# Position attention with unnormalised turned weights and heads spread by DMA, and low rank rows made on four groups of 32 output rows

### What is the reference?

```python
def _L0_cond2_ref(x, ada_emb, base_layer, w1, b1, w2, b2, ln_g, ln_b):
    ...
    ae = _layernorm(ada_emb, ln_g, ln_b)
    h = jax.nn.gelu(ae @ w1 + b1, approximate=False)
    xw = h @ w2 + b2                       # 32 x 4096
    x_a, x_b = jnp.split(xw, 2, axis=-1)
    x_a = x_a.reshape(b, d, RANK)
    x_b = x_b.reshape(b, d, RANK)
    layer = base_layer[None, :, :] + jnp.einsum('bdr,bkr->bdk', x_a, x_b)
    out = jnp.einsum('btc,bco->bto', x, layer)
    return x + out
...
def _L0_ffn_ref(hidden_states, ...):       # S = 32 sequences, B = 256 positions
    ...
    scores = jnp.einsum('bgqsd,bgtd->bgqst', qb, kb) * scale
    scores = jnp.where(causal, scores, jnp.finfo(scores.dtype).min)
    attn = jax.nn.softmax(scores, axis=-1)
    ao = jnp.einsum('bgqst,bgtd->bgqsd', attn, vb)
    ...
    h1 = hidden_states + proj
    ln2 = _layer_norm(h1, ln2_weight, ln2_bias)
    ...                                    # router, 8 experts
    return h1 + moe_out.reshape(S, B, H)
...
x = x + _L0_attn_ref(_L0_cond_ref(x, cond_1024, ...), ...)
x = x + _L0_ffn_ref(_L0_cond2_ref(x, cond_1024, ...), ...)
```

### What was edited?

In the opening, the product for `xw` writes four blocks of 512 columns to four groups of 32 output rows of one bank, so that a bank holds 128 rows; additions, copies and the low parts are then done on 128x512 instead of 32x512, twice instead of eight times. The product moves behind the value product of the first pipeline step, the order of the loads changes, and 32 small products are issued ahead of the first load's wait. The row sum that the opening stored (`total12`) is no longer made; the first attention's rows are stored instead.

In the position stage, the pipeline is one step shorter (`DEPTH`). The weights are turned before they are divided; the product with the values has the turned weights as its stationary operand and 68 moving columns of values, of which 4 add the weights up. VectorE takes the reciprocal of these sums and scales the 64 columns of output, and TensorE turns the result in sixteen 64x64 products. The spread keys and values of steps 2 to 31 are written by eight DMAs a step into tiles whose other parts stay zero. The residual is added on GpSimd instead of on TensorE, and the copies of ScalarE are made for two groups at once.

```diff
 G = T // TG
 U2 = 2
 I2 = G // U2
-DEPTH = 2
+DEPTH = 1
...
-            for name in ("cond", "gate", "query", "value", "bias"):
+            for name in ("first", "cond", "gate", "query", "value", "bias", "tables"):
                 load(name)
             pipeline(step, -2, -1)
-            for name in ("added", "layer0", "layer1", "layer2", "layer3", "tables", "base", "rest"):
+            for name in ("layer0", "added", "layer1", "base", "rest"):
                 load(name)
...
-                sp.wait_ge(xw_low_did, XW // 2 * (side + 1))
+                sp.wait_ge(xw_low_did, side + 1)
                 for k, part in enumerate(parts):
-                    sp.dma_start(pr.stacks[:, k * RANK:(k + 1) * RANK, side, :],
-                                 part[:, side * HALF:(side + 1) * HALF].bitcast(F32).rearrange("b (r n) -> b r n", r=RANK)
-                                 ).then_inc(stacked, 16)
+                    rows = pr.stacks[:, side, k * RANK:(k + 1) * RANK, :]
+                    sp.dma_start(rows.rearrange("b (q m) n -> q b (m n)", q=QUARTERS),
+                                 part[:, side * CHUNK:(side + 1) * CHUNK].bitcast(F32)).then_inc(stacked, 16)
...
-            wait_loads(pe, "gate")
+            pe.wait_ge(prepared, 1)
+            for _ in range(WARM):
+                t.matmul(ps[7][:, 0:P], pr.onesb[:], pr.onesb[:], start=True, stop=True)
+            wait_loads(pe, "first")
...
-            pe.wait_ge(*at("gelu"))
-            for i in range(XW):
-                if i == 1:
-                    pe.wait_ge(*at("route"))
-                if i % (XW // 4) == 0:
-                    wait_loads(pe, f"layer{i // (XW // 4)}")
-                if i >= 4:
-                    pe.wait_ge(xw_added, i - 3)
-                for ic in range(DC):
-                    ins = t.matmul(at_xw[i % 4][0:S, :], h2[:, ic, :], w2[:, ic, i * CHUNK:(i + 1) * CHUNK],
-                                   start=(ic == 0), stop=(ic == DC - 1))
-                ins.then_inc(pe_set, 1)
-
-            pe.wait_ge(xw_added, XW)
-            for b in range(RANK * DC):
-                ins = t.transpose(at_xwT[:, b * S:(b + 1) * S], xw[:, HALF + b * P:HALF + (b + 1) * P], pr.ident[0:S, 0:S])
-            ins.then_inc(folding, 1)
+
+            def stack_product():
+
+                pe.wait_ge(*at("gelu"))
+                pe.wait_ge(*at("route"))
+                for side in range(2):
+                    wait_loads(pe, f"layer{side}")
+                    for ic in range(DC):
+                        for q in range(QUARTERS):
+                            i = side * QUARTERS + q
+                            ins = t.matmul(at_xw[side][q * S:(q + 1) * S, :], h2[:, ic, :],
+                                           w2[:, ic, i * CHUNK:(i + 1) * CHUNK],
+                                           start=(ic == 0), stop=(ic == DC - 1), skip_group_check=True)
+                    ins.then_inc(pe_set, 1)
+
+            def stack_turns():
+
+                pe.wait_ge(xw_added, 2)
+                for b in range(CHUNK // P):
+                    ins = t.transpose(at_xwT[:, b * P:(b + 1) * P], xw[:, CHUNK + b * P:CHUNK + (b + 1) * P], pr.ident)
+                ins.then_inc(folding, 1)
...
+                if k == 0:
+                    wait_loads(dve, "added")
+                    for side in range(2):
+                        cols = slice(side * CHUNK, (side + 1) * CHUNK)
+                        dve.wait_ge(*at("xw_in", side))
+                        v.tensor_tensor(xw[:, cols], at_xw[side][:], b2[:, cols], ALU.add).then_inc(xw_added, 1)
...
-            for i in range(XW):
-                cols = slice(i * CHUNK, (i + 1) * CHUNK)
-                if i == 0:
-                    wait_loads(dve, "added")
-                dve.wait_ge(*at("xw_in", i))
-                v.tensor_tensor(xw[:, cols], at_xw[i % 4][0:S, :], b2[:, cols], ALU.add).then_inc(xw_added, 1)
-                if i > 0:
-                    low_part(i - 1)
-            low_part(XW - 1)
...
+            pipeline(step, 0, 1)
+            for side in range(2):
+                low_part(side)
...
+            def key_heads(j):
+                after(sp, pe_did["score"], j - 2, U2 - 1)
+                after(sp, pe_did["vT"], j - 2, U2 - 1)
+                for g in range(NKV):
+                    rows = slice(g * HD, (g + 1) * HD)
+                    sp.dma_start(kvd[j % 2][rows, :, g * TG * S:(g + 1) * TG * S],
+                                 pr.pairs[rows, j, U2 * DC * P:].rearrange("p (u n) -> p u n", u=U2)
+                                 ).then_inc(kv_in[j % 2], 16)
+                    rows = slice(KV1 + g * HD, KV1 + (g + 1) * HD)
+                    sp.dma_start(kvd[j % 2][rows].rearrange("p u n -> p (u n)").rearrange("p (m n) -> p m n", n=P)
+                                 [:, :, g * S:(g + 1) * S], pr.kv[rows, j]).then_inc(kv_in[j % 2], 16)
+
...
-                                        .broadcast_to([P, TG * NKV, S]), ALU.mult).then_inc(pool_did["soft"], 1)
+                    if k > 1:
+                        pool.wait_ge(stored, 16 * (k - 1))
+                    after(pool, dve_did["h1"], k - 1, U2 - 1)
+                    g.tensor_tensor(res[:], h1[:, :, 0:D], x12[(k - 1) % 2][:, :, 0:D], ALU.add
+                                    ).then_inc(pool_did["res"], 2)
...
-                if has(k):
-                    for u in places:
-                        after(pool, dve_did["rden"], k, u)
-                        g.tensor_tensor(pw[k % 2][u][:], pw[k % 2][u][:], den[:, u, :].unsqueeze(2)
-                                        .broadcast_to([P, TG * NKV, S]), ALU.mult).then_inc(pool_did["soft"], 1)
...
+                if has(k - 1):
+                    after(pe, act_did["ao"], k - 2, U2 - 1)
+                    for u in places:
+                        after(pe, dve_did["norm"], k - 1, u)
+                        for t in range(TG):
+                            for jp in range(2):
+                                rows = slice(jp * KV1, (jp + 1) * KV1)
+                                ins = t_.matmul(ps_v[1][rows].rearrange("p (u h t s) -> p u t h s", u=U2, h=2, t=TG)[:, u, t],
+                                                ao[rows, u, t * KV1:(t + 1) * KV1],
+                                                pr.cst[rows, C_ID + jp * KV1:C_ID + (jp + 1) * KV1]
+                                                .rearrange("p (h s) -> p h s", h=2), start=True, stop=True)
+                        ins.then_inc(pe_did["turn"], 1)
+                for u in places:
+                    if has(k):
+                        after(pe, act_did["exp"], k, u)
+                        if k > 0:
+                            after(pe, dve_did["norm"], k - 1, u)
+                        for t in range(TG):
+                            ins = t_.transpose(ps_w[u][:, t * P:(t + 1) * P],
+                                       pw[u][:, t * NKV:(t + 1) * NKV, :].rearrange("p g s -> p (g s)"), pr.ident)
+                        ins.then_inc(pe_did["wT"], 1)
+                    if has(k - 1):
+                        after(pe, act_did["ao"], k - 1, U2 - 1)
+                        after(pe, dve_did["h1"], k - 2, u)
+                        if u == 0:
+                            for m in chosen_at(k - 2):
+                                pe.wait_ge(rank_out, m + 1)
                         for h in range(2):
-                            ins = t_.matmul(ps_h[u][:, 0:WIDE], aoT[u][:, h].rearrange("p t s -> p (t s)"),
+                            ins = t_.matmul(ps_h[u][:, 0:WIDE],
+                                            aoT[:, u, h * TG * S:(h + 1) * TG * S],
                                             pr.wproj[:, h, :], start=(h == 0), stop=(h == 1), skip_group_check=True)
                         ins.then_inc(pe_did["h"], 1)
...
+                if has(k):
+                    after(pe, act_did["v"], k, U2 - 1)
+                    for u in places:
+                        after(pe, act_did["wT"], k, u)
                         for t in range(TG):
-                            ins = t_.transpose(ps_w[u][:, t * P:(t + 1) * P],
-                                       pw[(k - 1) % 2][u][:, t * NKV:(t + 1) * NKV, :].rearrange("p g s -> p (g s)"),
-                                       pr.ident)
-                        ins.then_inc(pe_did["wT"], 1)
-                if k == I2 + 2:
-                    layer1(0, range(0, 1))
-                if k == 1:
-                    pe.wait_ge(values_blank, 2 * U2)
-                if has(k - 1):
-                    for u in places:
-                        after(pe, act_did["wT"], k - 1, u)
-                        after(pe, act_did["v"], k - 1, u)
-                        for t in range(TG):
-                            ins = t_.matmul(ps_w[u][:, t * P:(t + 1) * P], vb[(k - 1) % 2][u][:, t, :],
-                                            pwT[u][:, t].rearrange("p j s -> p (j s)"), start=True, stop=True)
```

(192 more changed lines are left out.)

296 lines of the change are left out of this document (140 added, 156 removed).

### What did one profiled run look like?

How to read it: one execution, slowest core, us unless ns; L and a number is a source line. 1 busy time by engine, 2 the same in 40 slices (tenths; PEclk the granted TensorE clock), 3 DMA queues, 4 the chain that set the end, 5 groups by cost and what they waited for, 6 DMA issues and landing times.

```text
span 1151.4 us, 25041 instructions
## 1 busy us (share of the span) xinstructions
PE 1086.0 (94%) x8034; PEld 995.3 (86%) x8036; DVE 919.8 (80%) x2311; ACT 811.8 (71%) x1840; POOL 550.9 (48%) x504
## 2 busy tenths in 40 slices
PE   6899999999999889999999998899999999999995
PEld 4699999999999678888787776788999999999995
DVE  6767877877776569999999987998777777778772
ACT  2467776777776569888888887766757777777761
POOL 0021221212212223378887776488865646655556
PEclk9999999999999879999999999899999999999998
DMA  8532443533521203245445476478787878776754
GB/s 305 121 100 97 149 124 116 156 116 115 156 78 60 76 29 101 85 150 164 151 146 160 152 213 225 115 200 222 183 194 192 202 192 206 187 189 163 196 125 58
DMA packets 119019, 171.82 MB, mean 149 GB/s; under 512 B 14508, under 2 KB 90188, under 8 KB 118860
## 3 DMA queue, kind: packets, MB, share of 16 engines
q1 hardware_dynamic: 92300, 136.00, 37.7%
q0 software_dynamic: 26592, 34.24, 16.0%
HBM read 104.04 MB, written 67.97 MB: 149 GB/s over the span
## 4 chain that ended last, share of the span: by engine, by line
PE 33%; DVE 14%; issue 8%; ACT 4%; POOL 3%; DMA 3%; POOLq 0%; SPq 0%; ACTq 0%; DVEq 0%
PE gh L184 4%; PE gh L183 4%; PE gh L182 4%; PE gw L1547 3%; POOL out_rows L1465 2%; PE gw L182 2%; PE gw L183 2%; PE gw L184 2%; PE gv L184 2%; PE gv L182 2%; PE gv L183 2%; DVE gden L1976 2%; DMA out_rows<-y,row 2%; PE gs L1513 2%; PE gs L190 1%
## 5 line engine op out<-in xcount | busy, mean ns | idle before, releaser
L1465 POOL DMA_INDIRECT out_rows<-y,row x142 | 240.0, 1690 | 154.6 <-DVE y L2119 80.2
L182 PE MATMUL gh<-w2h,hh 128*128 128x256 f32 x568 | 161.8, 285 | 3.5 <-issue 2.6
L184 PE MATMUL gh<-w2h,hl 128*128 128x256 f32 x568 | 161.6, 285 | 0.0
L183 PE MATMUL gh<-w2l,hh 128*128 128x256 f32 x568 | 161.6, 285 | 0.0
L1659 ACT ACTIVATE xh<-gs,ln 128x512 fp32r<-128x512 f32 (+1 forms) x78 | 53.4, 736 | 112.0 <-PE gs L190 112.0
L1435 POOL DMA_INDIRECT slot_rows<-kept,slot x104 | 108.3, 1041 | 28.8 <-issue 28.8
L182 PEld LDWEIGHTS gh<-w2h,hh 128*128 128x128 f32 x568 | 109.8, 193 | 5.1 <-issue 4.0
L183 PEld LDWEIGHTS gh<-w2l,hh 128*128 128x128 f32 x568 | 109.8, 193 | 1.1
L184 PEld LDWEIGHTS gh<-w2h,hl 128*128 128x128 f32 x568 | 109.7, 193 | 0.0
L941 POOL TENSOR_TENSOR layer_low<-whole,layer_high 128x528 fp32r<-128x528 f32 x32 | 41.7, 1327 | 127.9 <-ACT layer_high L859 127.9
L2012 DVE TENSOR_TENSOR hl<-h,hh 128x512 fp32r<-128x512 f32 (+1 forms) x156 | 91.3, 636 | 6.9 <-ACT h L1680 4.8
(11 more groups left out here) (392 smaller groups left out, 3891.3 us busy)
## 6 DMA issues: line engine op xcount, KB each, us to landing
w1e<-in_moe_w SPq DMA_DIRECT2D x39, 512.0 KB, 6.1
w2e<-in_moe_w SPq DMA_DIRECT2D x39, 512.0 KB
xr<-slot_rows SPq DMA_DIRECT2D x32, 532.0 KB, 5.7
xg<-x_rows SPq DMA_DIRECT2D x62, 260.0 KB, 2.9
x_rows<-x SPq DMA_DIRECT2D x32, 264.0 KB, 2.9
xT<-in_xT SPq DMA_DIRECT2D x32, 256.0 KB, 2.7
x<-in_x SPq DMA_DIRECT2D x32, 256.0 KB, 3.4
out_rows<-res SPq DMA_DIRECT2D x64, 128.0 KB, 2.4
```

The source lines that it names most:

```text
L182: nc.tensor.matmul(out, at_a(ah), at_b(bh), start=first, stop=False, skip_group_check=True)
L183: nc.tensor.matmul(out, at_a(ah), at_b(bl), start=False, stop=False, skip_group_check=True)
L184: return nc.tensor.matmul(out, at_a(al), at_b(bh), start=False, stop=last, skip_group_check=True)
L1465: g.indirect_dma_start(out=out, out_offset=bass.IndirectOffsetOnAxis(ap=row[m % NR][:, t:t + 1], axis=0), in_=y[m % 2][:, t, :], in_offset ...
```

### What were the times without the change?

| what | value |
|---|---|
| time, median of the runs | 1155.13 us |
| fastest run | 1151.75 us |
| span of the profiled execution, which is also its own time | 1151.4 us |
| TensorE busy | 1086.0 us (94%) |
| VectorE busy | 919.8 us (80%) |
| ScalarE busy | 811.8 us (71%) |
| GpSimd busy | 550.9 us (48%) |
| mean granted TensorE clock | 0.981 |
| position stage, about | 404 to 690 us |

### What did the forecast say?

VectorE was taken to bound the position steps, with TensorE the limit after the change. Gains of 8 us (opening), 5 us (steps) and 6 us (end) summed to 19 us, from 1155 to 1136 us, range 1112 to 1164 us.

### What happened to the run time?

The kernel now needs 3.0% more time.

The changed kernel takes 1185.55 us against 1153.44 us for the kernel before, run beside it: 1.030 times as long, 95% interval 1.026 to 1.034. One of the four runs of the kernel before took 1768.98 us; it stands in that median but not in the ratio, which is formed from the fast runs. The profiled execution's own time is 1187.7 us, with a span of 1185.9 us.

The account below looks back on a forecast made before the run.

Parts of the forecast that it names:

- The product on four row groups: Opening: TensorE's product for the low rank rows, 13.9 us, may overlap on four row groups and take 3.5 to 7 us.
- The trip through memory: Opening: rows go through memory only after the first pipeline step has begun, which can stall the second by some 3 us.
- The steps: Position stage: VectorE falls from 8.75 to about 6.7 us, TensorE becomes the limit; step 8.6 us, 5 us less over 32.
- the price of moving the residual from TensorE to GpSimd: Position steps: TensorE loses the residual product, 1.03 us per step; no cost on GpSimd was counted.
- The strongest way to the other side: Position steps: shorter pipeline makes one chain, step 9.7 us, 30 us over the stage, 1172 us; slower by over 2% 0.08.
- The end of the position pipeline: End of the position stage: one step less of drain saves about 6 us, since the experts start earlier.
- the sixteen small turns: Position steps: TensorE gains sixteen small turns, about 1.1 us per step.
- the products with the values: Position steps: 68 columns instead of 128 gain little; 32-column products still take 0.12 us each, against 0.13 us for 128.
- The 8 us of the opening: Opening: gain of 8 us from the overlapped product and fewer VectorE additions and low parts, against the stall for rows.

### Why was the prediction wrong?

The prediction was 19 us less, and 32 us more were measured, outside its range of 1112 to 1164 us. The causes were two, and each was shown by an edit that left the rest of the change in place: a store that used a fifth of the DMA engines' time in the opening, and an addition on GpSimd that held up VectorE in the steps. With the store written behind one dimension of 128 rows the kernel took 1172.1 us, with the addition made to wait for VectorE's shift 1161.2, with both 1153.6, as long as the kernel before (0.998, interval 0.995 to 1.001).

**The product on four row groups** was expected to take 3.5 to 7 us instead of 13.9. It took 3.64 us. This step was right, and it is not what decided.

**The trip through memory** was expected to stall the second pipeline step of the opening by some 3 us. This term of the sum was mis-sized: TensorE waited 11.9 us for the rows and 2.9 us for the router's. The opening became 9.4 us longer, where 8 us less were forecast. The new store has the four row groups as its outermost dimension, and its 1.5 MB went at about 100 GB/s with a DMA busy share of 0.2. With the same bytes behind one dimension of 128 rows they went at about 380 GB/s, and the wait for the rows was 1.8 us. The Trainium skill's page "DMA: Bandwidth & Descriptors" ("Why a DMA increments its semaphore by 16 and not by 1") says that the number of engines is the largest up to 16 that divides the slowest dimension of both sides; by that it is 4 of 16 here, and the measured ratio of the rates, 0.26, agrees. The diff showed that dimension, `q b (m n)` with q = 4, and the prediction priced the trip without it.

The stall also had a follow-up: behind it TensorE worked at the lower of its two levels, 1.2 GHz. The granted clock was 0.50 from 60 to 70 us and 0.51 from 70 to 80, behind ten microseconds with 0.71 us of TensorE work.

**The steps** were expected to fall from 8.75 to 8.6 us, since VectorE's load would fall and TensorE would be the limit. They grew: the 28 steps behind the first three took 9.39 us each, 18.0 us more in all, and the first three 7.8 us more (7.2 of these were left with the addition moved). The step that failed is the price of moving the residual from TensorE to GpSimd: the prediction took the 1.03 us off TensorE's side and put nothing on the other. GpSimd's addition takes 1.26 us, and it held up a short VectorE instruction in 30 of the 32 steps. In 17 of them that was the shift, which has two elements per partition and took over 1.1 us instead of 0.16; in 13 it was an instruction of the routing just ahead of the shift, a comparison (1.28 us in the median instead of 0.22) or a type conversion (0.65 instead of 0.17). Behind the shift stand the largest scores on VectorE and, on ScalarE, the row normalisation and then the exponential; over 140 us TensorE waited 17.5 us for the exponential. When GpSimd was made to wait for the shift, with no work left out, the shift took 0.16 us in every step, the 28 steps 8.61 us each, and the kernel was 24.3 us faster. So the forecast of 8.6 us came out once the one missing term was taken away. The Trainium skill's page "SBUF — State Buffer" ("Who interferes with whom") says that a VectorE instruction with two SBUF inputs contends with a GpSimd instruction that reads SBUF, and that the port pair the two share is an exclusive lock; the trace agrees for the shift (in one step shift and addition end within 0.02 us of each other, at 503.78 and 503.76 us). The profile before had the sign of it: there the same shift took 0.65 us in the median, 0.16 at its shortest, beside a GpSimd multiplication of 1.04 us.

**The strongest way to the other side**, as the prediction named it, was one long chain of scaling, shift, row normalisation, exponential, turning and copies, with a step of 9.7 us. Over all 31 steps the mean is 9.67 us, but the first three are in it; the later ones took 9.39. The mechanism was only half of it. The chain is why a delay of the shift reaches TensorE at all; but the chain without the delay is not long: with the addition moved, the later steps took 8.61 us, less than in the kernel before.

**The end of the position pipeline** was expected to give 6 us. From the last scores to the end of the routing it gave 1.3 us.

**Why the kernel with both edits only draws level.** In the later steps the forecast gain is there: 8.61 us instead of 8.75, 3.9 us over 28 steps. It is small because TensorE was close behind VectorE. VectorE's work fell from 8.4 to 6.4 us a step, but TensorE's stayed at 8.2 us (8.1 before): the sixteen small turns cost about what was estimated, 1.15 us in one step with the drain of the last one, and the products with the values got only a little cheaper, 1.90 us for the sixteen instructions of a step instead of 2.05, with 68 columns instead of 128. The 3.9 us were lost again at the ends of the stage: the first three steps took 30.7 us instead of 27.9, and the last two products with `causalb` lie 2.6 us apart instead of 1.1. What makes the first three longer stays open.

The 8 us of the opening did not come either. The earlier first step (its scores at 29.30 us in the changed kernel, at 40.99 before) was lost again in waits for rows that go through memory: with the stores rewritten alone, TensorE still waited 4.6 us for the router's rows, and the second step's scores came at 61.66 us against 61.74 before. Behind them the granted clock was 0.55 from 60 to 70 us, after ten microseconds with 3.68 us of TensorE work; in the kernel before it was 1.00 there. That the router's rows are what holds this step is read from the waits; it wasn't tried to bring them forward.

### What carries over to other kernels?

When a change rewrites a transfer, look at the outermost dimension of both its sides before its bytes: four groups outermost cost a factor of almost four in rate. When work moves to GpSimd, look at which short VectorE instructions come at that moment and what stands behind them; a two-element instruction that takes most of a microsecond in the profile is such a case, and one more wait can be cheaper than none. And taking load off the busiest engine gains only up to the next one: here 2 us less work of VectorE a step made the step 0.14 us shorter, as TensorE was busy for 8.1 of its 8.75 us already.

### What was not expected of the hardware?

The four row groups gave nearly the full factor: 32 instructions of 512 columns in 3.64 us instead of 13.9 us, 3.8 times. GpSimd's addition did not hold up everything on VectorE: with the stores rewritten and the addition behind the shift, the largest scores, read from PSUM, took 0.68 us while the addition ran, as in the median of the whole run (0.684):

```profile
495.14 0.68 DVE L1988 TENSOR_REDUCE gmax<-gs 128x16 f32<-128x512 f32 x1
495.21 1.28 POOL L1451 TENSOR_TENSOR res<-h,xg 128x512 f32<-128x512 f32 x1 [0.48 <-DVE shift L1982]
```
